# Second feed-forward layer of a two-layer network: tiles gathered by indices from one-hot products, weights put on at the tiles' end, last of the shared expert behind the tiles

## The chip, the cores and the metric

The kernel runs on one core of a Trainium2 chip. The metric is the device time of one execution in microseconds (us), median of the runs. Nothing is shared with another core.

## The reference, cut to what matters

The input has 16 batches of 128 tokens with 256 features, 2048 tokens in all. Two layers follow each other, each an attention and a feed-forward part with a gate. The change lies in the feed-forward part of the second layer:

```python
logits = x @ gate_w.T                       # x: 2048 x 256, normalised; 8 experts
probs = softmax(logits)
routing_weights, selected = top_k(probs, 2)
routing_weights = routing_weights / routing_weights.sum(-1)
out = (silu(x @ shared_gate.T) * (x @ shared_up.T)) @ shared_down.T      # 352 hidden
y_e = (silu(x @ expert_gate[e].T) * (x @ expert_up[e].T)) @ expert_down[e].T   # 176 hidden
out = out + sum over the two chosen e of routing_weight * y_e
x = x + tanh(g_ffn[1]) * out
```

Each token has two pairs of token and expert, so there are 4096 pairs. Everything is computed in float32.

## The kernel before, in words

The work of each engine is a program of its own, written out by hand; engines wait for each other by semaphores, and each engine works its list off in order. So the order of the lines in a function is the order on that engine.

The 4096 pairs are sorted by expert and cut into tiles of 128 rows, of which there are at most 39, so that each tile belongs to one expert. DVE computes the routing in `route1_steps` (L1423 to L1565): the two best experts of each token, for each pair its place in the sorted order (`SI1`), for each tile its expert (`ETi`), and the weights (`w1`). The places need counts over all tokens, and those are products on PE (`counts`, L1279), whose operand `C1` DVE makes in 16 small additions.

POOL then scatters the normalised rows to their places in a buffer `xe1` in HBM, 32 indirect DMAs of 128 rows (L1411); a row carries two more numbers, its token and its expert. In the first layer's attention SP fills this buffer with zeros (13 DMAs, `early_loads`, L1876), so that places without a pair hold zeros. SP loads the tiles from it one by one (L1706), four buffers ahead.

While that goes on PE computes the shared expert: 12 chunks of 512 tokens by 128, 128 or 96 hidden units (`shared_hidden`, L1257 for the gate and L1261 for the other factor), to which ACT applies Silu (L1369) and DVE the multiply (L1646), and 16 output blocks of 128 tokens (`shared_down`, L1275), which DVE adds to `X` (L1651). Only then come the tiles (L1302 on): for each the transposes (L1308), the first products with the expert's weights (L1316), the transposes of the hidden part (L1324) and the second products (L1333), interleaved over four tiles. ACT copies the transposed tile (L1374), applies Silu (L1379) and copies the result to SBUF (L1384); DVE multiplies (L1680), copies (L1688) and computes from the two extra numbers of a row where its result belongs (`DI`, L1673 and L1683). POOL scatters the result there (L1417), to `yt` in HBM. When all tiles are done SP loads `yt` in eight DMAs (L1713), DVE adds both results of a token, each times its weight, to `X` (L1693, L1696), and SP stores `X` (L1716).

## Time and profile before

| | us |
|---|---|
| median of 3 runs (lowest, highest) | 839.47 (838.81, 840.45) |
| profiled execution | 845.94 |
| its span | 843.8 |
| busy: PE, DVE, ACT, POOL | 677.3, 527.4, 375.2, 321.0 |
| granted TensorE clock, mean over the span | 0.922 |

The span is one profiled execution, and the times of the rows below are its times, from the span's start. The second layer's feed-forward part begins at about 625 us with DVE's routing; its tiles start at 718.71 and end at 818.27. A busy time says how long an engine had an instruction in work; the chain of waits says which work, followed back from the end, each step was released by.

### The profile page before, as it was taken

What the parts mean: (1) busy time and instruction counts of PE and PEld (TensorE: products, weight loads), DVE (VectorE), ACT (ScalarE), POOL (GpSimd) and SP (SyncE); (2) the same over time, 40 slices, a digit from 0 to 9 for tenths busy, and PEclk for the clock granted to TensorE, in tenths of its full rate; (3) what the DMA queues carried; (4) which work ended last, traced back from release to release, by engine and by line L of the source; (5) the groups of instructions that cost most, each with busy time, mean ns of one, the idle gap of its engine ahead of it and who ended that gap; (6) DMA issues with size and microseconds to landing.
All of it is one profiled execution on the core that took longest, in us unless ns stands there. A gap on an engine that the chain in (4) does not pass through costs nothing.

```text
span 843.8 us, 13705 instructions
## 1 busy us (share of the span) xinstructions
PE 677.3 (80%) x4734; PEld 359.4 (43%) x4735; DVE 527.4 (63%) x1292; ACT 375.2 (44%) x625; POOL 321.0 (38%) x339
## 2 busy tenths in 40 slices
PE   0589999999999997779177787799888469999970
PEld 0133333333333466666033343344334246677750
DVE  2479989888894894342597677878556012233326
ACT  1028787877785543334245455566221000333330
POOL 1643544534011005543876666521003730233440
PEclk9999999999999999889659899999988869999995
DMA  7425545566313504975478878631001220233318
GB/s 184 116 53 140 153 115 143 152 176 158 109 43 93 174 12 84 181 173 157 115 181 189 196 179 201 150 97 45 16 1 48 102 76 0 76 100 100 94 53 298
DMA packets 107181, 99.90 MB, mean 118 GB/s; under 512 B 22285, under 2 KB 93226, under 8 KB 106858
## 3 DMA queue, kind: packets, MB, share of 16 engines
q1 hardware_dynamic: 97162, 74.35, 32.2%
q0 software_dynamic: 8016, 21.54, 11.4%
q10 hardware_dynamic: 1936, 3.15, 1.4%
q8 instruction: 38, 0.62, 0.3%
q14 instruction: 29, 0.24, 0.1%
HBM read 46.42 MB, written 23.14 MB: 82 GB/s over the span
## 4 chain that ended last, share of the span: by engine, by line
PE 48%; DVE 14%; issue 12%; POOL 11%; another core or an unknown queue 4%; DMA 4%; SPq 3%; ACT 2%; POOLq 0%; ACTq 0%; DVEq 0%
PE O L350 9%; PE S L314 8%; POOL spare L205 6%; PE ST L1316 6%; DVE mx L461 3%; POOL QKc L214 2%; PE M L1333 2%; PE ST L322 2%; PE S L1333 2%; PE ST L1257 2%; PE M L398 2%; POOL QKs L223 2%; PE M L392 1%; PE ST L779 1%
## 5 line engine op out<-in xcount | busy, mean ns | idle before, releaser
L461 DVE TENSOR_REDUCE mx<-S 128x2 f32<-128x512 f32 x384 | 250.4, 684 | 56.3 <-PE S L314 54.0
L247 ACT ACTIVATE PX<-ST 128x1024 f32<-128x1024 f32 x192 | 196.2, 1023 | 106.6 <-PE ST L322 95.2
L314 PE MATMUL S<-QS 62*128 62x256 bf16 (+1 forms) x768 | 153.7, 296 | 41.0 <-DVE mx L461 21.7
L322 PE MATMUL ST<-QS 64*128 64x256 bf16 (+1 forms) x768 | 144.1, 282 | 17.2 <-DMA QS<-mxT 17.2
L350 PE MATMUL O<-PX,VA 128*32 128x256 f32 x1536 | 124.3, 397 | 0.1
L314 PEld LDWEIGHTS S<-QS 62*128 62x128 bf16 (+1 forms) x768 | 50.2, 99 | 154.8 <-DVE mx L461 88.5
L205 POOL DMA_INDIRECT spare<-ye,GI x64 | 67.3, 1051 | 30.0 <-SPq L1865 14.4
L1417 POOL DMA_INDIRECT yt<-QKc,DI x39 | 37.9, 972 | 99.2 <-ACT QKc L1384 92.5
L322 PEld LDWEIGHTS ST<-QS 64*128 64x128 bf16 (+1 forms) x768 | 54.3, 98 | 34.1 <-DMA QS<-mxT 20.3
L622 POOL DMA_INDIRECT PX<-xn,TI x32 | 33.6, 1049 | 63.8 <-DVE spare L1002 44.1
L186 POOL TENSOR_TENSOR X<-X,rd 128x256 f32<-128x256 f32 x16 | 11.6, 726 | 113.0 <-ACT rd L255 113.0
L1316 PE MATMUL ST<-EGU,Cb 128*128 x156 | 53.9, 469 | 0.3 <-ACT Cb L1374 0.3
L214 POOL TENSOR_TENSOR QKc<-QKc,QKs 128x512 f32<-128x512 f32 x32 | 37.5, 1172 | 43.7 <-ACT QKs L287 42.3
L350 PEld LDWEIGHTS O<-PX,VA 128*32 128x32 f32 x1536 | 30.6, 108 | 42.4 <-issue 40.7
L1411 POOL DMA_INDIRECT xe<-spare,SI x32 | 31.3, 977 | 33.2 <-DVE tl L1535 23.8
L1257 PE MATMUL ST<-QS,SG 128*128 128x512 f32 (+1 forms) x48 | 26.7, 684 | 16.1 <-DVE QS L1646 16.1
L223 POOL TENSOR_TENSOR QKs<-QKc,QKs 128x512 bf16<-128x512 f32 x32 | 37.1, 1160 | 3.1 <-ACT QKs L290 1.5
L1369 ACT ACTIVATE QS<-ST 128x512 f32<-128x512 f32 (+1 forms) x12 | 7.0, 595 | 70.2 <-remote 36.0
L190 POOL TENSOR_TENSOR rs<-ve,mhalf 128x1 f32<-128x1 f32 x32 | 18.1, 566 | 49.7 <-DVE ve L453 48.5
L376 PE MATMUL M<-Xn,Wq 128*128 128x256 f32 x32 | 13.5, 510 | 24.7 <-POOL Xn L194 22.9
L1316 PEld LDWEIGHTS ST<-EGU,Cb 128*128 128x128 f32 x156 | 27.2, 194 | 9.2 <-issue 1.1
L239 ACT ACTIVATE OS<-O 128x512 f32<-128x512 f32 x48 | 28.1, 585 | 3.0 <-PE O L350 3.0
(280 smaller groups left out, 1120.1 us busy)
## 6 DMA issues: line engine op xcount, KB each, us to landing
QS<-QKs SPq DMA_DIRECT2D x192, 128.0 KB
xe<-spare SPq DMA_DIRECT2D x13, 387.0 KB
PX<-xe SPq DMA_DIRECT2D x39, 129.0 KB
Cb<-in_ctx SPq DMA_DIRECT2D x32, 128.0 KB, 3.4
EGU<-in_ew SPq DMA_DIRECT2D x16, 256.0 KB, 4.3
on<-OS SPq DMA_DIRECT2D x32, 128.0 KB
ye<-QKc SPq DMA_DIRECT2D x32, 128.0 KB
QS<-yt SPq DMA_DIRECT2D x8, 512.0 KB, 9.6
```

The lines of the kernel that those rows point to most:

```text
L205: e.indirect_dma_start(out=M["GA"][b7 % 2][:, T * k:T * k + T], out_offset=None, in_=M["ye_d"], in_offset=bass.IndirectOffsetOnAxis(ap=M[" ...
L214: e.tensor_tensor(Q[:, :, :], Q[:, :, :], part_of(S, 0), ALU.subtract).then_inc(A.res1, 1)
L223: e.tensor_tensor(part_of(S, 2), Q[:, :, :], part_of(S, 1), ALU.subtract).then_inc(A.res2, 1)
L247: e.activation(M["PX"][pair % 4][:, :], M["ST"][pair % 2][:, :], ACT.Exp, scale=A.scale).then_inc(A.exp, 1)
L314: got = e.matmul(M["S"][n % 2][:, 256 * a:256 * a + 256], QS[:, 0, 128 * a:128 * a + 128], QS[:, 1, :], start=True, stop=True)
L322: got = e.matmul(M["ST"][(NP * t + k // 2) % 2][:, 512 * u + 256 * a:512 * u + 256 * a + 256], QS[:, 1, 128 * a:128 * a + 128], QS[:, 0, : ...
L350: got = e.matmul(M["O"][32 * u:32 * u + 32, 256 * (quad % 2):256 * (quad % 2) + 256], M["VA"][b % 2][:, a, 4 * quad + u, :], M["PX"][pair ...
L461: e.tensor_reduce(M["mx"][b % 2][:, :, A.row_of_max(head)], M["S"][n % 2][:, :].rearrange("p (a s) -> p a s", a=2), AX.X, ALU.max, negate= ...
L1257: got = e.matmul(gate[0:size, :], M["SG"][:, a, lo:lo + size], XT[:, a, 512 * g:512 * g + 512], start=(a == 0), stop=(a == 1))
L1316: got = e.matmul(BK[3 + 2 * (j % 2)][:, 0:2 * I1], M["XeT1"][j % 2][:, 128 * a:128 * a + 128], M["EGU"][:, bass.ds(expert[j], 1), a, :], s ...
L1333: got = e.matmul(BK[1 if j % 2 else 7][:, 0:T], M["HT1"][j % 2][0:HALF, 128 * a:128 * a + 128], M["ED"][:, bass.ds(expert[j], 1), a, :], s ...
L1417: e.indirect_dma_start(out=M["yt_d"], out_offset=bass.IndirectOffsetOnAxis(ap=M["DI"][:, i % 4:i % 4 + 1], axis=0), in_=M["YE"][i % 4][:, ...
```

## The change

The buffer `xe1`, the zero fill, the scatter and the loads of the tiles are gone. SP stores the normalised rows in the order of the tokens to `xn1` in HBM at the end of the second attention (`ffn1_sp_meanwhile`), and behind each row the token's two weights (2048 pieces of 8 bytes). POOL gathers the rows of a tile from there by a list of indices (`TI1`), eight tile buffers ahead. The list is the inverse of the places: DVE splits each place into tile and row, makes a one-hot matrix over rows (`OC1`) and one over tiles (`RT`), multiplies the latter by a number of the pair (`RR1`), and PE multiplies them, 32 products of 128 by 128 by 78 (`table`). From the result DVE computes the gather list, the target list `DI1` of all tiles at once, and two masks (`K0n`, `K1n`) that say which of the row's two weights counts. DVE picks the weight of each row of a tile (`WS`), and ACT puts it on in the copy of the result. The counts work in bf16 with two wide additions in place of the 16 small ones.

Of the shared expert chunks 0 to 8 and output blocks 0 to 7 stay ahead of the tiles; blocks 8 to 11, chunks 9 to 11 and blocks 12 to 15 stand behind the last tile. The results are added at the end without a weight, two batches at once (`results_added`), loaded in 16 DMAs.

```diff
+AHEAD, DOWN = 3 * len(SHARED), 2 * GB
...
     def shared_down(g):
-        w.wait_ge(G.hu, len(SHARED) * (g + 1))
+        w.wait_ge(G.hu, turn(len(SHARED) * g + 2) + 1)
         for b in range(GB):
             n = GB * g + b
             w.wait_ge(G.fx, n - 1)
+            if n >= DOWN:
+                w.wait_ge(G.ey, NT)
...
-        w.wait_ge(G.dve, G.at["C"])
-        e.matmul(BK[0][:, 0:NB * E1], M["before"][:, :], flat(M["A1"]), start=True, stop=False)
-        e.matmul(BK[0][:, 0:NB * E1], M["ones"][:, :], M["C1"][:, 0:NB, :].rearrange("p b e -> p (b e)"),
-                 start=False, stop=True)
-        e.matmul(BK[0][:, NB * E1:NB * E1 + E1], M["ones"][:, :], M["C1"][:, NB, :], start=True, stop=True).then_inc(G.pos, 1)
-    for k in range(1, 3):
-        shared_hidden(e, w, G, M, 0, k)
+        w.wait_ge(G.dve, G.at["S4"])
+        before = BK[0][:, 0:NB * E1]
+        e.matmul(before, M["beforeh"][:, :], M["A1"][:, E1:E1 + NB * E1], start=True, stop=False)
+        for b in range(1, NB, 4):
+            e.matmul(before[:, E1 * b:NB * E1], M["onesh"][:, :], M["A4"][:, 0:E1 * (NB - b)], start=False, stop=(b + 4 > NB))
+        for b in range(3, NB, 4):
+            got = e.matmul(BK[0][:, NB * E1:NB * E1 + E1], M["onesh"][:, :], M["A4"][:, E1 * b:E1 * b + E1],
+                           start=(b == 3), stop=(b == NB - 1))
+        got.then_inc(G.pos, 1)
+    def table(q):
+        w.wait_ge(G.dve, G.at["OH", q])
+        w.wait_ge(G.rp, 1)
+        for n in range(16 * q, 16 * q + 16):
+            got = e.matmul(BK[0][:, 0:2 * NT], M["OC1"][:, n, :], M["RR1"][:, n, :, :].rearrange("p v i -> p (v i)"),
+                           start=(n == 0), stop=(n == UNITS - 1))
+        got.then_inc(G.tab, 1)
+    shared_hidden(e, w, G, M, 1, 2)
     counts()
-    for k in range(3):
-        shared_hidden(e, w, G, M, 1, k)
-    for g in range(NGRP):
-        shared_down(g)
-        if g + 2 < NGRP:
-            for k in range(3):
-                shared_hidden(e, w, G, M, g + 2, k)
+    shared_hidden(e, w, G, M, 3, 4, 5, 6, 7)
+    table(0)
+    table(1)
+    shared_down(0)
+    shared_hidden(e, w, G, M, 8)
+    shared_down(1)
...
+    w.wait_ge(G.dve, G.at["KF"])
...
-            w.wait_ge(G.ldx[i % 4], G.base + 16 * (i // 4 + 1))
+            w.wait_ge(G.gx[i % 8], G.gx0[i % 8] + 16 * (i // 8 + 1))
...
+    shared_down(2)
+    shared_hidden(e, w, G, M, 9, 10, 11)
+    shared_down(3)
...
+    w.wait_ge(G.dve, G.at["R"])
+    e.activation(M["RR1"][:, :, 1, :], M["RT"], ACT.Copy, scale=M["pcol"][:, 0:1]).then_inc(G.rp, 1)
+    activated(*range(6, AHEAD))
...
+            e.activation(M["YE"][j % 4][:, :], BK[1 if j % 2 else 7][:, 0:T], ACT.Copy,
+                         scale=M["WS"][:, j % TILES:j % TILES + 1]).then_inc(G.ey, 1)
+    activated(*range(AHEAD, len(SHARED) * NGRP))
...
-    w.wait_ge(M["w_z"], 16 * ZEROS + 16)
-    w.wait_ge(G.dve, G.at["SI"])
-    w.wait_ge(G.xn, NB)
-    for b in range(NB):
-        for k in range(K1):
+    w.wait_ge(G.row, G.row0 + 16 * NGRP)
+    w.wait_ge(G.wrow, G.wrow0 + 16)
+    w.wait_ge(G.dve, G.at["TI"])
+    for i in range(NT + TILES + 3):
+        if i < NT:
+            w.wait_ge(G.tp, NB // 2 + i - TILES + 1)
+            w.wait_ge(G.dj, i - TILES + 1)
             e.indirect_dma_start(
-                out=M["xe1_d"], out_offset=bass.IndirectOffsetOnAxis(ap=M["SI1"][:, b, k:k + 1], axis=0),
-                in_=M["XN1"][:, b, :], in_offset=None, bounds_check=NT * P - 1, oob_is_err=False).then_inc(G.scat, 16)
-    for i in range(NT):
-        w.wait_ge(G.dj, i + 1)
-        w.wait_ge(G.ey, i + 1)
-        e.indirect_dma_start(
-            out=M["yt_d"], out_offset=bass.IndirectOffsetOnAxis(ap=M["DI"][:, i % 4:i % 4 + 1], axis=0),
-            in_=M["YE"][i % 4][:, :], in_offset=None, bounds_check=NB * C * K1 - 1, oob_is_err=False
-        ).then_inc(G.sty[i % 4], 16)
+                out=M["XE1"][i % TILES], out_offset=None, in_=M["xn1_d"],
+                in_offset=bass.IndirectOffsetOnAxis(ap=M["TI1"][:, i:i + 1], axis=0),
+                bounds_check=NB * C - 1, oob_is_err=False).then_inc(G.gx[i % 8], 16)
+        j = i - TILES - 3
+        if j >= 0:
+            w.wait_ge(G.ey, j + 1)
+            e.indirect_dma_start(
+                out=M["yt_d"], out_offset=bass.IndirectOffsetOnAxis(ap=M["DI1"][:, j:j + 1], axis=0),
+                in_=M["YE"][j % 4][:, :], in_offset=None, bounds_check=NB * C * K1 - 1, oob_is_err=False
+            ).then_inc(G.sty[j % 4], 16)
...
-    for b in range(NB):
-        last()
-        step(e.tensor_tensor(Cn[:, b + 1, :], Cn[:, b, :], A[:, b, :], ALU.add))
-        if b % 4 == 3:
-            yield
-    G.at["C"] = done[0]
...
+    step(e.tensor_tensor(M["RT"], io[:, 0:NT].unsqueeze(1).to_broadcast([P, UNITS, NT]), each_of(ti, NT), ALU.is_equal))
+    G.at["R"] = done[0]
...
+    step(e.tensor_tensor(M["RR1"][:, :, 0, :], M["RT"], M["unit"][:, :].unsqueeze(2).to_broadcast([P, UNITS, NT]), ALU.mult))
+    yield
+    at = io[:, 0:P].unsqueeze(1).to_broadcast([P, 16, P])
+    for q in range(2):
+        step(e.tensor_tensor(M["OC1"][:, 16 * q:16 * q + 16, :], at, each_of(ci, P)[:, 16 * q:16 * q + 16, :], ALU.is_equal))
+        G.at["OH", q] = done[0]
...
+    tab = M["BK"][0]
+    w.wait_ge(G.tab, G.tab0 + 2)
+    step(e.tensor_scalar(M["DIf"][:, :], tab[:, 0:NT], float(-C), float(UNITS * C), ALU.mult, ALU.add))
+    last()
+    step(e.tensor_tensor(M["DI1"][:, :], M["DIf"][:, :], tab[:, NT:2 * NT], ALU.add))
+    last()
+    step(e.tensor_scalar(M["TI1"][:, :].bitcast(I32), M["DI1"][:, :].bitcast(I32), NB * C - 1, None, ALU.bitwise_and))
+    G.at["TI"] = done[0]
+    step(e.tensor_scalar(M["K0n"][:, :], tab[:, 0:NT], NB + 0.5, None, ALU.is_gt))
+    step(e.tensor_scalar(M["K1n"][:, :], tab[:, 0:NT], NB + 0.5, None, ALU.is_lt))
+    G.at["KF"] = done[0]
...
+    def results_added(*pairs):
+        for n in pairs:
+            xb, y = M["X"][:, 2 * n:2 * n + 2, :].rearrange("p b t -> p (b t)"), M["YT"][n]
+            w.wait_ge(G.ldy[n], G.ldy_from[n] + 16 * K1)
+            e.tensor_tensor(y[:, 0:2 * T], y[:, 0:2 * T], y[:, 2 * T:4 * T], ALU.add).then_inc(G.x, 1)
+            w.wait_ge(G.x, 2 * n + 1)
+            w.wait_ge(G.fx, 2 * n + 2)
+            e.tensor_tensor(xb, xb, y[:, 0:2 * T], ALU.add).then_inc(G.x, 1)
...
+    for n, count in enumerate((8, 3, 3, 9, 7, 3, 2, 1)):
+        routed(count)
         shared_hidden(n)
     for _ in steps:
         pass
-    for n in range(4, 6):
-        shared_hidden(n)
-    for g in range(NGRP):
-        for b in range(GB):
-            shared_added(GB * g + b)
-        if g + 2 < NGRP:
-            for k in range(3):
-                shared_hidden(3 * (g + 2) + k)
+    shared_added(0)
+    shared_hidden(8)
+    shared_added(1)
...
+            e.tensor_scalar(ws, x[:, T:T + 1], M["K0n"][:, i:i + 1], None, ALU.mult).then_inc(G.di, 1)
...
+            e.scalar_tensor_tensor(out=ws, in0=x[:, T + 1:T + 2], scalar=M["K1n"][:, i:i + 1], in1=ws,
+                                   op0=ALU.mult, op1=ALU.add).then_inc(G.dj, 1)
...
-    for n in range(NB):
-        xb, y = M["X"][:, n, :], M["YT"][n // 8][:, 512 * (n % 8):512 * (n % 8) + 512]
-        w.wait_ge(G.ldy[n // 2], G.ldy_from[n // 2] + 16)
-        w.wait_ge(G.dve, G.at["w"])
-        e.scalar_tensor_tensor(out=xb, in0=y[:, 0:T], scalar=M["w1"][:, n, 0:1], in1=xb,
-                               op0=ALU.mult, op1=ALU.add).then_inc(G.x, 1)
-        w.wait_ge(G.x, 2 * n + 1)
-        e.scalar_tensor_tensor(out=xb, in0=y[:, T:2 * T], scalar=M["w1"][:, n, 1:2], in1=xb,
-                               op0=ALU.mult, op1=ALU.add).then_inc(G.x, 1)
+    shared_added(2)
+    results_added(0, 1)
+    shared_hidden(9)
+    results_added(2)
+    shared_hidden(10)
+    results_added(3)
+    shared_hidden(11)
+    results_added(4, 5)
+    shared_added(3)
+    results_added(6, 7)
...
+    def store(*groups):
+        for g in groups:
+            w.wait_ge(G.xn, GB * g + GB)
+            e.dma_start(M["xn1_d"].rearrange("(b p) t -> p b t", p=P)[:, GB * g:GB * g + GB, 0:T],
+                        M["XN1"][:, GB * g:GB * g + GB, :]).then_inc(G.row, 16)
+    def at(n):
+        if n == NB:
+            store(0, 1)
+        if n == NB + 1:
+            store(2)
+        if n == NB + 2:
+            store(3)
...
-    w.wait_ge(G.scat, 16 * NB * K1)
     w.wait_ge(G.dve, G.at["w"])
-    for i in range(NT):
-        w.wait_ge(G.tp, NB // 2 + i - 3)
-        w.wait_ge(G.di, i - 3)
-        e.dma_start(M["XE1"][i % 4], M["xe1_d"][P * i:P * i + P, :]).then_inc(G.ldx[i % 4], 16)
+    e.dma_start(M["xn1_d"].rearrange("(b p) t -> p b t", p=P)[:, :, T:ROW], M["w1"][:, :, :]).then_inc(G.wrow, 16)
     for u in range(4):
         w.wait_ge(G.sty[u], 16 * len(range(u, NT, 4)))
-    w.wait_ge(G.fd, NB)
-    yt = M["yt_d"].rearrange("(b c k) t -> c b (k t)", c=P, k=K1)
+    yt = M["yt_d"].rearrange("(k b c) t -> c k b t", c=P, k=K1)
     for n in range(NB // 2):
-        to = M["YT"][n // 4][:, 1024 * (n % 4):1024 * (n % 4) + 1024].rearrange("p (b t) -> p b t", b=2)
-        e.dma_start(to, yt[:, 2 * n:2 * n + 2, :]).then_inc(G.ldy[n], 16)
+        to = M["YT"][n].rearrange("p (k b t) -> p k b t", k=K1, b=2)
+        for k in range(K1):
+            e.dma_start(to[:, k, :, :], yt[:, k, 2 * n:2 * n + 2, :]).then_inc(G.ldy[n], 16)
     for n in range(NB // 2):
-        w.wait_ge(G.x, 4 * n + 4)
+        w.wait_ge(G.x, 2 * n + 2)
...
-            if n < ZEROS:
+            if n == 0:
```

POOL's list, the end of it, before: L1390 belongs to the normalisation, L1411 is the scatter of the rows, L1417 that of the results.

```order
193 L190 TENSOR_TENSOR rs<-ve,mhalf 128x1
194 L214 TENSOR_TENSOR QKc<-QKc,QKs 128x512
195 L223 TENSOR_TENSOR QKs<-QKc,QKs 128x512
196 L1390 TENSOR_TENSOR frs<-fve,mhalf 128x4 x4
197 L1411 DMA xe<-spare,SI 4992x258 x32
198 L1417 DMA yt<-QKc,DI 4096x256 x39
```

The same place after: L1462 gathers a tile (`xn` by `TI` into the row buffer `PX`), L1469 scatters a result.

```order
196 L1439 TENSOR_TENSOR frs<-fve,mhalf 128x4 x4
197 L1462 DMA PX<-xn,TI 128x258 x12
198 L1469 DMA yt<-QKc,DI 4096x256
199 L1462 DMA PX<-xn,TI 128x258
200 L1469 DMA yt<-QKc,DI 4096x256
201 L1462 DMA PX<-xn,TI 128x258
202 L1469 DMA yt<-QKc,DI 4096x256
203 L1462 DMA PX<-xn,TI 128x258
204 L1469 DMA yt<-QKc,DI 4096x256
```

The block of 32 scatters has gone; 12 gathers stand first, and then gather and scatter alternate up to the last gather, with 12 scatters behind it.

PE's list ahead of the tiles, before: the last eight output blocks (L1275), then the register loads of the tiles' experts (L1300).

```order
1494 L1275 MATMUL M<-SDn,QS 128x256 x3
1495 L1275 MATMUL S<-SDn,QS 128x256 x3
1496 L1275 MATMUL M<-SDn,QS 128x256 x3
1497 L1275 MATMUL S<-SDn,QS 128x256 x3
1498 L1275 MATMUL M<-SDn,QS 128x256 x3
1499 L1275 MATMUL S<-SDn,QS 128x256 x3
1500 L1275 MATMUL M<-SDn,QS 128x256 x3
1501 L1275 MATMUL S<-SDn,QS 128x256 x3
1502 L1300 TENSOR_LOAD ETi x2
1503 L1301 ISA x4
```

The same place after: L1276 and L1280 are the chunk, L1318 the table, L1296 the output blocks.

```order
1481 L1318 MATMUL S<-spare,RL 128x78 x32
1482 L1296 MATMUL M<-SDn,QS 128x256 x3
1483 L1296 MATMUL S<-SDn,QS 128x256 x3
1484 L1296 MATMUL M<-SDn,QS 128x256 x3
1485 L1296 MATMUL S<-SDn,QS 128x256 x3
1486 L1276 MATMUL ST<-QS,SG 96x512 x2
1487 L1280 MATMUL ST<-QS,SP 96x512 x2
1488 L1296 MATMUL M<-SDn,QS 128x256 x3
1489 L1296 MATMUL S<-SDn,QS 128x256 x3
1490 L1296 MATMUL M<-SDn,QS 128x256 x3
1491 L1296 MATMUL S<-SDn,QS 128x256 x3
1492 L1334 TENSOR_LOAD ETi x2
```

The table stands where chunk 8 would start; of the 16 output blocks 8 are left ahead of the loads, and of the 12 chunks 9.

PE's list behind the tiles, before: it ends with the last tile's second products (L1333).

```order
1885 L1324 MATMUL ST<-ident,Xn 88x128 x2
1886 L1333 ISA
1887 L1333 MATMUL S<-EDs,on 128x256
1888 L1333 ISA
1889 L1333 MATMUL S<-EDs,on 128x256
1890 L1333 ISA
1891 L1333 MATMUL M<-EDs,on 128x256
1892 L1333 ISA
1893 L1333 MATMUL M<-EDs,on 128x256
```

After: behind them (L1368) stand four blocks, three chunks and four blocks.

```order
1884 L1296 MATMUL M<-SDn,QS 128x256 x3
1885 L1296 MATMUL S<-SDn,QS 128x256 x3
1886 L1296 MATMUL M<-SDn,QS 128x256 x3
1887 L1296 MATMUL S<-SDn,QS 128x256 x3
1888 L1276 MATMUL ST<-QS,SG 128x512 x2
1889 L1280 MATMUL O<-QS,SP 128x512 x2
1890 L1276 MATMUL ST<-QS,SG 128x512 x2
1891 L1280 MATMUL ST<-QS,SP 128x512 x2
1892 L1276 MATMUL ST<-QS,SG 96x512 x2
1893 L1280 MATMUL O<-QS,SP 96x512 x2
1894 L1296 MATMUL M<-SDn,QS 128x256 x3
1895 L1296 MATMUL S<-SDn,QS 128x256 x3
```

Eight output blocks and three chunks have moved behind the last tile.

DVE's list behind the last tile, after: L1740 adds an output block, L1748 adds two results of a token, L1751 adds them to `X`, L1734 is the multiply of a chunk.

```order
827 L1748 TENSOR_TENSOR spare<-spare 128x512
828 L1751 TENSOR_TENSOR X<-X,spare 128x512
829 L1748 TENSOR_TENSOR spare<-spare 128x512
830 L1751 TENSOR_TENSOR X<-X,spare 128x512
831 L1734 TENSOR_TENSOR QS<-O,QS 128x512
832 L1748 TENSOR_TENSOR spare<-spare 128x512
833 L1751 TENSOR_TENSOR X<-X,spare 128x512
834 L1734 TENSOR_TENSOR QS<-ST,QS 128x512
835 L1748 TENSOR_TENSOR spare<-spare 128x512
836 L1751 TENSOR_TENSOR X<-X,spare 128x512
837 L1734 TENSOR_TENSOR QS<-O,QS 96x512
838 L1748 TENSOR_TENSOR spare<-spare 128x512
```

Before, 32 weighted additions (L1693 and L1696 in turn) stood here and nothing else; now blocks, pairs of batches and multiplies alternate.

## Rows read from the trace of the kernel before

**Rows 1.** Page, part 4: share of the span by engine, chain that ended last.

```profile
PE 48%; DVE 14%; issue 12%; POOL 11%; another core or an unknown queue 4%; DMA 4%; SPq 3%; ACT 2%; POOLq 0%; ACTq 0%; DVEq 0%
```

**Rows 2.** Busy time by stage, 1 core (x: instructions).

```profile
638.00:690.00 52.00, 34.49 (x90) 17.93 (x89) 13.42 (x35) 3.57 (x6) 31.28 (x32) 0.80 0.27 91
719.00:819.00 100.00, 98.94 (x468) 72.44 (x466) 33.46 (x154) 38.39 (x117) 36.30 (x38) 0.98 0.29 89
```

**Rows 3.** Timeline of PE: start, us, instruction, wait.

```profile
637.62 0.80 PE L1281 MATMUL S<-PX,before 128*128 128x128 f32 x2 [2.52 <-DVE PX L1489]
```

**Rows 4.** Chain of waits in order of time, 637 to 720: start, us, what.

```profile
639.40 3.78 PE ST L1257 x4
643.18 2.24 PE O L1261 x4
...
651.20 11.74 another core or an unknown queue
...
662.98 5.64 another core or an unknown queue
...
669.24 16.22 another core or an unknown queue
...
686.08 2.28 another core or an unknown queue
...
702.40 1.72 PE ST L1257 x4
...
705.84 1.30 PE M L1275 x6
...
716.23 2.48 issue
718.71 0.45 PE S L1308 x2
```

**Rows 5.** Waits, 640 to 720: us in total, times, longest.

```profile
ACT QS L1369 <- remote: 36.0, 3, 17.4
```

**Rows 6.** Timeline of POOL, the scatters, first and last of 32.

```profile
643.06 1.09 POOL L1411 DMA_INDIRECT xe<-spare,SI  x1 [23.77 <-DVE tl L1535]
644.46 0.99 POOL L1411 DMA_INDIRECT xe<-spare,SI  x1 [0.30 <-issue]
...
682.81 0.97 POOL L1411 DMA_INDIRECT xe<-spare,SI  x1 [0.30 <-issue]
```

**Rows 7.** Timeline of all engines behind the last tile.

```profile
817.24 1.03 PE L1333 MATMUL M<-EDs,on 88*128 x4
...
819.93 0.97 POOL L1417 DMA_INDIRECT yt<-QKc,DI  x1 [0.30 <-issue]
822.16 4.78 SPq L1713 DMA_DIRECT2D QS<-yt  x8
826.42 0.48 DVE L1693 SCALAR_TENSOR_TENSOR X<-QS,w,X 128x256 f32<-128x256 f32 x1 [9.64 <-DMA QS<-yt]
...
840.70 0.48 DVE L1696 SCALAR_TENSOR_TENSOR X<-QS,w,X 128x256 f32<-128x256 f32 x1
```

**Rows 8.** Lines L982, L745, L926: ns min/median/max, first and last start.

```profile
L982 DVE TENSOR_TENSOR spare<-iota,spare x1: 2293/2293/2293, 306.0 to 306.0; 128x2048 bf16<-128x2048 f32 x1
...
L745 PE MATMUL M<-OS,PX x64: 193/193/203, 317.5 to 320.9; 128*128 128x64 bf16 x64
...
L926 DVE TENSOR_TENSOR spare<-spare x2: 693/693/693, 283.4 to 293.2; 128x512 f32<-128x512 f32 x2
```

**Rows 9.** Line L622, the gathers of layer 0: ns min/median/max.

```profile
L622 POOL DMA_INDIRECT PX<-xn,TI x32: 992/998/1905, 322.7 to 375.0; - x32
```

**Rows 10.** Groups of 626 to 844: busy us, mean ns, idle before.

```profile
L1417 POOL DMA_INDIRECT yt<-QKc,DI x39 | 37.9, 972 | 99.2 <-ACT QKc L1384 92.5 <-DVE DI L1683 3.9 <-issue 2.8
```

**Rows 11.** Chain of waits, 322 to 358, during the gathers of layer 0.

```profile
341.79 1.87 another core or an unknown queue
```

238 lines of the change are left out of this document (136 added, 102 removed).

## The prediction

> **What bounds the kernel now.** I read the page's chain of waits by engine first: PE carries 48% of it, and "another core or an unknown queue" has 4%, which on one core is a wait that no engine in the profile explains [rows 1]. All of these 4% are met again in one place. The busy table by stage shows it: from 638 to 690 us, while POOL issues its 32 scatters, PE is busy for only 34.49 us of 52, at a granted clock of 0.80, whereas in the tile loop it is busy for 98.94 us of 100 [rows 2]. So the second feed-forward layer has two limits: in the tile loop PE itself, and ahead of it something else.
>
> The chain of waits in order of time says what. The counts go to PE at 637.62 [rows 3] and the tile loop starts at 718.71 [rows 4]: 81.1 us. PE's own work in between is nine chunks of the shared expert at 2 x 1.72 = 3.44 us, 16 output blocks at 1.30, the counts at about 1.8 (637.62 to the 639.40 at which the next chunk starts) and the register loads at 2.48 [rows 3, 4]: 31.0 + 20.8 + 1.8 + 2.5 = 56.1. The other 25 us are lost. The reader is to see where: the first chunk takes 3.78 + 2.24 instead of 3.44 (the granted clock is low there), and then come four pieces that no engine explains, 11.74 + 5.64 + 16.22 + 2.28 = 35.9 us [rows 4]. They are not all loss, since PE worked on in parts of them. The list of waits names the sufferer: ACT, whose Silu of a shared chunk started 36.0 us late in three waits although PE had finished the chunk [rows 5]. In time these waits coincide with the scatters: 32 indirect DMAs from 643.06 to 683.78, 1.28 us apart, with only 0.30 us between one and the next [rows 6]; the last unexplained piece ends at 688.36, 4.6 us after POOL has stopped, and nothing like it follows. In the tile loop, with one indirect DMA of 0.97 us per tile of about 2.5 us, there is none.
>
> After the tiles comes a tail: PE ends at 818.27, the last scatter is issued at 819.93, the results are loaded from 822.16 on, DVE adds them from 826.42 to 841.18, and the span ends at 843.8 [rows 7]: 25.5 us.
>
> **The change, part by part.**
> *Ahead of the tiles.* The scatter of 32 rows, its wait for DVE's list of positions and the 39 loads behind it go. The counts reach PE earlier: the chain of 16 small additions is replaced by two additions, with one more multiply of a chunk ahead; I take 636.05 for 637.62. After them stand, on PE, chunks 3 to 7 (17.2 us, and the first up to 2.6 us dearer as now), so that these end at about 656.6. DVE meanwhile has the routing and the new tables: an equality of 32 x 39 elements and a product of the same size (1248 elements each; by 2.29 us for 2048 an estimate of 1.4 us each), two one-hot matrices at 2.29 us, five multiplies at about 0.69 (the row of 128x512), and some thirty steps of 0.2 to 0.5. The last multiply ahead of the table has to wait for chunk 7 (656.6), and behind it stand five steps for the tiles' experts and the three that make the indices: about 660.3. The 32 table matmuls lie in front of that; the 64 of layer 0 start within 3.4 us (317.5 to 320.9), waits included, so 32 cost 1.7 us at most, and I take 1.3 [rows 8].
> PE then goes on with the first four output blocks (the third waits for DVE's addition, which is queued behind the index steps until 660.5), chunk 8 and four more blocks: 663.7, 667.1, 672.3; with 2.5 us of register loads the first tile starts at 674.8. In the form of a sum: 6 chunks 20.6 + 8 blocks 10.4 + counts 0.8 + table 1.3 + loads 2.5 + some 3.1 of cold clock and waiting = 38.7 from 636.05. Against 718.71 this is 43.9 us earlier. What is late next would be the gathered rows: POOL's first gather starts at 660.3, and by the layer-0 gathers (0.99 to 1.91 us, median 1.00, plus 0.30 between two) [rows 9] eight have been issued by 671, so the first rows are there some 8 us ahead of need. If the indices came 8 us later, they would begin to cost.
> The normalised rows are stored by SP, four stores of 512 KB, in the last part of layer 1's attention, and the weights (2048 pieces of 8 bytes) behind them. Behind the stores SP has the last small transfers of the attention. I take 0, since that part has other work on every engine; from below it is 0, from above 2.4 us, four issues at the 0.60 us that each of the results' loads takes on SP (4.78 us for eight [rows 7]), if the last attention blocks were to wait for all of them. The zero fill of 13 x 387 KB in layer 0's attention goes; I take 0: DMA has 4% of the whole chain [rows 1], most of it in other stages, so a gain of 1 us is as much as I allow.
>
> *The tiles.* PE's work per tile is unchanged: 718.71 to 818.27 is 99.6 us, 2.49 us per tile at 39 tiles and the pipeline's ends [rows 4, 7]. ACT's copy gets a scale: at most 0.1 us on an engine that is idle for more than half of a tile. DVE keeps two small instructions for two. POOL is what changes: now it issues one indirect DMA per tile, afterwards one gather and one scatter, 2 x 1.28 = 2.57 us per tile against PE's 2.49 [rows 6, 10], over the 27 tiles in which both alternate. That leaves POOL 27 x 0.08 = 2.2 us behind, which eight row buffers and four result buffers absorb. So I take 0. If the buffers did not cover it, the price would be those 2 us.
>
> *Behind the tiles.* Four blocks, chunks 9 to 11 and four blocks are now behind PE's last tile, 10.4 + 10.3 = 20.7 us of PE work. Counted from PE's last tile instruction: blocks 5.7, chunk 9 at 9.2, chunk 10 at 12.6; the results' loads can start at about +3.9 as now, and the first pair of batches is there at +8.1 [rows 7]. DVE's two additions of 128x512 take 0.69 each [rows 8]; chunk 11 waits for chunk 9's multiply, which stands behind the first two pairs, and ends at 16.1, its multiply at 16.9, pairs 4 and 5 at 19.7. The last four blocks wait in twos for DVE's additions and end at 22.9; the additions end at 23.4, the last two pairs at 26.3, and the last store takes 2.6 as now. That is +28.9 for +25.5: 3.4 us dearer. From below, were DVE never waiting for PE, it is 25; from above, with the loads in pieces half as large and twice as many issues, 33.
>
> Sum: -43.9 + 0 + 3.4 = -40.5. The profiled execution took 845.94 (span 843.8), 6.47 over the median of the three runs, 839.47. By its terms the new time is 805.4, and with the same distance the median is 799.
>
> **The rivals.**
> *A. The stall is not the scatters' doing and stays.* The four pieces lie in the stretch where the shared expert's chunks are handed from PE to ACT to DVE, and these chunks stay. For it: the waiting engine is ACT, which shares no data with the scatters, and no record ties the two. Against it: the lateness begins about 11 us into the series and ends with it, and later chunks are prompt (chunks 9 to 11 at 1.72 + 1.72 [rows 4]). It would leave up to all of the 25 us: 799 + 25 = 824, or 812 if half stays beside the gathers.
> The Trainium skill, in "SBUF — State Buffer" (section "Who interferes with whom"), speaks for this rival: a DMA never contends with a compute engine, PE and ACT never wait on anyone, and only DVE and GpSimd share a port pair. By it ACT's 36.0 us would have another origin and 824 would be the time. The trace agrees only in part: the shared pair can explain a late DVE, but it is ACT that is late, and only while POOL issues.
>
> *B. The late hand-offs come back inside the tile loop; this is the one that ends slower.* If indirect DMAs issued without pause make hand-offs late, the change has more of them: 78 for 71, and from 660 on POOL is issuing nearly without pause, 27 x 2.57 = 69 us in the tile loop and 10 us ahead of it. Now 40.7 us of issuing cost 25 us, 0.62 us per us. At that rate 79 us cost 49: 799 + 49 = 848. It decides from 40.5/79 = 0.51 us lost per us of issuing, which is a tile period of 4.0 instead of 2.49 us over the 27 tiles. Against it: POOL's queue runs dry as soon as PE is late, so the series breaks itself; and layer 0's tiles have gathers at the same 1.3 us distance, with one piece of 1.87 us in the chain there, 19 us into the series [rows 9, 11]. For it: that piece exists. At that mild rate (1.87 in 19 us, 0.1) it is 8 us, and between the two rates a wide field: 807 to 830 for the mild form.
>
> *C. The tail or the loads cost more.* If the loads of 256 KB in 1 KB pieces land later, or PE pays at each of its four restarts behind a wait what the first chunk after the counts paid (6.02 for 3.44, 2.6 us [rows 4]), the tail costs 4 to 12 us more: 803 to 811.
>
> **How the numbers follow.** Forecast (stall gone, tile loop at 2.49 us): 0.54, with its own range of 794 to 806. A: 0.11. B mild: 0.17; B in full: 0.10. C: 0.08. Faster by over 0.2% (1.7 us, about what a measurement of this kernel can tell from no change) are the forecast, A, B mild and C, less a little: 0.89; B in full is mostly slower, 0.08, and in between lies 0.03. The range that leaves out at most 2 in 10 reaches from 789, the lower bounds of the tail and of the zero fill with a 6 us distance to spare, to 830, the upper end of A and of mild B.
>
> **What would show it.** Right: no unexplained pieces between the counts and the first tile, the first tile near 675 us, PE busy above 95% in the tile loop with a period near 2.49 us, and about 29 us from PE's last tile to the end. The stall was not the scatters' if ACT's Silu still waits for nothing that the profile explains before the tiles. B is right if such waits stand between tiles and POOL's gathers and scatters run 1.28 us apart meanwhile. C is right if DVE waits for loads, or PE's last chunks take more than 3.44 us. The prediction is wrong in its main step if the tile loop starts later than about 685 or takes more than 105 us.

## The result, and the profile after

The changed kernel takes 814.59 us (median of 10 runs, 809.46 to 820.40); the kernel before, run beside it, 840.73 us (median of 10, 838.81 to 846.25). The ratio is 0.9682, with a 95% interval of 0.9650 to 0.9713: 3.2% faster, 26 us. The forecast was 799, with a range of 789 to 830. So the direction was right and the gain was two thirds of the 40.5 us forecast. The profiled execution took 816.63 us (span 814.8, granted clock 0.944); against the 845.94 of before that is 29.3 us less.

The page's chain by engine shows at once what has gone: "another core or an unknown queue" had 4% [rows 1] and has 0%.

```profile
PE 54%; issue 13%; DVE 13%; POOL 12%; SPq 3%; DMA 3%; ACT 2%; POOLq 0%; another core or an unknown queue 0%; ACTq 0%; DVEq 0%
```

The chain of waits after, in order of time, from the counts (L1305) to the first tile (L1343). Columns: start, us, what.

```profile
634.25 0.23 PE S L1305
...
634.70 3.48 PE ST L1276 x4
...
653.67 1.18 PE S L1318 x32
...
668.93 2.55 issue
671.49 0.42 PE S L1343 x2
```

The counts start at 634.25, the table's 32 products take 1.18 us, the loads of the experts' numbers 2.55, and the first tile starts at 671.49. The four unexplained pieces of before [rows 4] have no counterpart. Only the first chunk behind the counts is still slow at first (3.48 for 1.72).

The loop over the tiles is read here from the first transposes' first start to the second products' last start (both at the row's end). Before, L1308 and L1333:

```profile
L1308 PE MATMUL S<-ident,PX x40: 270/274/421, 718.7 to 811.3; 128*128 128x128 f32 x40
...
L1333 PE MATMUL M<-EDs,on x80: 377/379/382, 725.7 to 817.9; 88*128 x80
```

After, L1343 and L1368:

```profile
L1343 PE MATMUL S<-ident,PX x40: 270/274/421, 671.5 to 779.0; 128*128 128x128 f32 x40
...
L1368 PE MATMUL M<-EDs,on x80: 377/379/478, 678.6 to 785.6; 88*128 x80
```

Before it is 718.7 to 817.9, 99.2 us; after it is 671.5 to 785.6, 114.1 us: 14.9 us more for the same products. The busy table of the changed kernel shows where they lie. Columns: from and to, us; then busy us (x: instructions) of PE, PE's weight loads, DVE, ACT and POOL; granted clock; busy share of the DMA engines; GB/s.

```profile
636.00:671.00 35.00, 32.94 (x127) 18.68 (x125) 20.83 (x45) 4.92 (x7) 8.06 (x8) 0.97 0.14 31
672.00:764.00 92.00, 82.48 (x363) 58.56 (x362) 28.23 (x122) 31.77 (x91) 59.36 (x59) 0.94 0.26 77
764.00:786.00 22.00, 21.95 (x105) 16.11 (x103) 7.80 (x32) 9.20 (x26) 9.49 (x10) 1.00 0.16 53
```

While POOL both gathers and scatters (672 to 764) PE is busy for 82.48 of 92 us (90%); in the last part, where POOL only scatters, for 21.95 of 22. Before it was 98.94 of 100 over the whole loop [rows 2].

Behind the tiles (PE's last tile instruction, the loads, the first and the last addition):

```profile
784.92 1.03 PE L1368 MATMUL M<-EDs,on 88*128 x4
...
789.95 9.15 SPq L1829 DMA_DIRECT2D spare<-yt  x16
...
793.39 0.69 DVE L1748 TENSOR_TENSOR spare<-spare 128x512 f32<-128x512 f32 x1 [0.89 <-DMA spare<-yt]
...
811.52 0.69 DVE L1751 TENSOR_TENSOR X<-X,spare 128x512 f32<-128x512 f32 x1
```

From the end of PE's last tile instruction, 785.95, to the span's end, 814.8, there are 28.9 us, against 25.5 before [rows 7]. So 47.2 us were gained ahead of the tiles, 14.9 lost in them and 3.4 behind them: 28.9 us, the difference of the two profiles but for 0.4.

How a loss inside the loop looks. Timeline of the changed kernel near 690 us; on ACT's row the bracket says how long it had been idle and what is taken to have ended that:

```profile
686.03 1.03 PE L1368 MATMUL S<-EDs,on 88*128 x4
...
688.14 1.03 POOL L1462 DMA_INDIRECT PX<-xn,TI  x1 [0.30 <-issue]
...
690.26 0.47 ACT L1431 ACTIVATE QKc<-S,WS 128x256 f32<-128x256 f32 x1 [3.93 <-PE M L1368]
...
691.54 1.02 POOL L1469 DMA_INDIRECT yt<-QKc,DI  x1 [2.36 <-ACT QKc L1431]
...
692.86 1.03 POOL L1462 DMA_INDIRECT PX<-xn,TI  x1 [0.30 <-issue]
```

POOL issues without a break, gather (L1462) and scatter (L1469) in turn, 0.30 us between two. PE's second products (L1368) end at 687.06, and ACT's copy of them, which takes over within 0.1 us where nothing is lost (from 684.57 to 684.61, one tile earlier), starts at 690.26, after POOL has fallen silent at 689.17 for want of a result to scatter. The list of waits of the loop (total us, times, longest) has ACT's among these as "remote", that is, with no engine behind them:

```profile
ACT QKc L1431 <- remote: 7.9, 5, 3.6
```

### The profile page after: what moved, and what is told of

Read it like the earlier page. It is cut to its first block, busy times and chain, and to the rows that moved or that the text cites. A ratio compares the mean times of both kernels' runs of the same rounds, so it can differ in the third digit from the quotient of the medians.

```text
span 814.8 us, 13698 instructions
## 1 busy us (share of the span) xinstructions
PE 680.2 (83%) x4769; PEld 357.3 (44%) x4770; DVE 530.2 (65%) x1271; ACT 379.6 (47%) x626; POOL 329.6 (40%) x346
## 3 DMA queue, kind: packets, MB, share of 16 engines
q0 software_dynamic: 8352, 22.47, 12.9%
## 4 chain that ended last, share of the span: by engine, by line
PE 54%; issue 13%; DVE 13%; POOL 12%; SPq 3%; DMA 3%; ACT 2%; POOLq 0%; another core or an unknown queue 0%; ACTq 0%; DVEq 0%
PE O L351 10%; PE S L315 9%; PE ST L1351 6%; POOL spare L206 6%; DVE mx L462 3%; PE ST L1276 2%; PE M L1368 2%; PE S L1368 2%; POOL QKc L215 2%; PE ST L323 2%; POOL QKs L224 2%; PE M L399 2%; PE M L393 1%; SPq L157 1%; PE ST L780 1%
## 5 line engine op out<-in xcount | busy, mean ns | idle before, releaser
L351 PE MATMUL O<-PX,VA 128*32 128x256 f32 x1536 | 126.2, 402 | 0.1
L206 POOL DMA_INDIRECT spare<-ye,GI x64 | 66.8, 1044 | 30.9 <-SPq L1985 15.3
L1462 POOL DMA_INDIRECT PX<-xn,TI x39 | 39.8, 1019 | 66.6 <-DVE K1n L1651 39.7
L1351 PE MATMUL ST<-EGU,Cb 128*128 x156 | 55.9, 482 | 7.3 <-issue 4.8
L623 POOL DMA_INDIRECT PX<-xn,TI x32 | 33.1, 1035 | 61.4 <-DVE spare L1003 44.1
L351 PEld LDWEIGHTS O<-PX,VA 128*32 128x32 f32 x1536 | 30.9, 109 | 43.1 <-issue 41.4
L1469 POOL DMA_INDIRECT yt<-QKc,DI x39 | 39.2, 1006 | 25.2 <-ACT QKc L1431 14.5
L1779 DVE TENSOR_TENSOR Xn<-ST,Xn 128x176 f32<-128x176 f32 x20 | 6.8, 342 | 46.4 <-ACT Xn L1424 27.1
L1351 PEld LDWEIGHTS ST<-EGU,Cb 128*128 128x128 f32 x156 | 28.1, 201 | 17.6 <-issue 9.7
L377 PE MATMUL M<-Xn,Wq 128*128 128x256 f32 x32 | 13.5, 510 | 24.6 <-POOL Xn L195 22.9
L240 ACT ACTIVATE OS<-O 128x512 f32<-128x512 f32 x48 | 28.1, 585 | 3.0 <-PE O L351 3.0
L703 PE MATMUL ST<-QS,SU 128*128 128x512 f32 x64 | 28.7, 599 | 0.1
```

The lines of the kernel that those rows point to most:

```text
L206: e.indirect_dma_start(out=M["GA"][b7 % 2][:, T * k:T * k + T], out_offset=None, in_=M["ye_d"], in_offset=bass.IndirectOffsetOnAxis(ap=M[" ...
L351: got = e.matmul(M["O"][32 * u:32 * u + 32, 256 * (quad % 2):256 * (quad % 2) + 256], M["VA"][b % 2][:, a, 4 * quad + u, :], M["PX"][pair ...
L623: e.indirect_dma_start(out=M["GX"][x % GATHERS], out_offset=None, in_=M["xn_d"], in_offset=bass.IndirectOffsetOnAxis(ap=M["TI"][:, x:x + 1 ...
L1351: got = e.matmul(BK[3 + 2 * (j % 2)][:, 0:2 * I1], M["XeT1"][j % 2][:, 128 * a:128 * a + 128], M["EGU"][:, bass.ds(expert[j], 1), a, :], s ...
L1462: e.indirect_dma_start(out=M["XE1"][i % TILES], out_offset=None, in_=M["xn1_d"], in_offset=bass.IndirectOffsetOnAxis(ap=M["TI1"][:, i:i + ...
L1469: e.indirect_dma_start(out=M["yt_d"], out_offset=bass.IndirectOffsetOnAxis(ap=M["DI1"][:, j:j + 1], axis=0), in_=M["YE"][j % 4][:, :], in_ ...
```

## The experiments

Theory S: an unbroken series of indirect DMAs on POOL makes the hand-offs between PE, ACT and DVE late, some microseconds into it, until it ends. (A hand-off is the start of one engine on what another has just finished.) The rivals: the waits of before belong to the shared expert's own hand-offs (A), the bytes moved count (T), or a POOL that is always busy (P). Times are compared with the kernel before as it ran on the same chip. Single executions differ by up to 7 us in when the second layer's routing starts: where no fill was added, its first sum on DVE lies between 619 and 626 us, and two executions on one chip have 619.27 and 624.17. So stages are compared, not clock times.

**Before without the scatters.** Of the 32 scatters none is issued; a fill of the results' buffer with zeros is added in layer 0.

```diff
-    for b in range(NB):
-        for k in range(K1):
-            e.indirect_dma_start(out=M["xe1_d"], ...
```

> The kernel before with the 32 scatters of the normalised rows left out (the tiles then hold zeros, the scatters of the results drop all their rows, and a buffer of zeros is written once more in layer 0). Theory S (an unbroken series of indirect DMAs on POOL makes hand-offs between PE, ACT and DVE late): no unexplained waits between the counts and the first tile, PE's own 56 us plus a few of cold clock, so the first tile at 695 to 700 us of the profile instead of 718.7, and a median 18 to 25 us under before, about 816 to 822. Rival A (the waits belong to the shared expert's own hand-offs): the waits stay, first tile at 715 to 719, median 838 to 842.

826.16 us against 843.78 (ratio 0.9803, 0.9745 to 0.9862), 17.6 us less, just short of what S expected; the added fill may cost some of it, since routing starts at 630.7 in this profile, 4.5 us later than in that of before. The chain from the counts on has chunks and blocks only, at full speed but for the first (the pieces of PE between these rows are of the same two lengths):

```profile
643.89 3.68 PE ST L1257 x4
...
656.16 1.30 PE M L1275 x6
```

The first tile starts at 700.0, and the loop is 99.5 us:

```profile
L1308 PE MATMUL S<-ident,PX x40: 270/274/417, 700.0 to 792.9; 128*128 128x128 f32 x40
...
L1333 PE MATMUL M<-EDs,on x80: 377/379/382, 707.2 to 799.5; 88*128 x80
```

From the routing's first sum (630.71; 626.22 before) to the first tile there are 69.3 us, against 92.5: 23.2 us of waiting came from the scatters. A has fallen.

**Before with the scatters in groups.** All 32 scatters, but seven waits for PE's progress in between.

```diff
+    turns = {4: (G.gate, 6), 8: (G.fd, 3), 12: (G.up, 7), 16: (G.up, 9), 20: (G.fd, 8), 24: (G.gate, 11), 28: (G.fd, 9)}
     for b in range(NB):
         for k in range(K1):
+            if 2 * b + k in turns:
+                w.wait_ge(*turns[2 * b + k])
             e.indirect_dma_start(
```

> The kernel before with all its 32 scatters, but in groups of four (5.1 us) that wait for PE's next chunk or output block, so that a break of about 1 us stands between groups and the last scatter ends at about 690 instead of 684. Theory S with breaks: no unexplained waits or under 5 us of them, first tile at 696 to 703 (in a profile whose routing starts as before's), median 18 to 25 us under before. Rival (32 scatters cost the same however they are spaced): the waits stay near 36 us, first tile at 715 or later, median at or above before's.

816.23 us against 840.79 (ratio 0.9736, 0.9675 to 0.9797): 24.6 us less, from seven waits alone. PE is busy for all of the 35 us in which POOL issues 24 of its scatters, and the granted clock is 1.00, against 0.80 before [rows 2]:

```profile
643.00:678.00 35.00, 35.00 (x111) 20.33 (x110) 9.03 (x16) 4.16 (x7) 23.35 (x24) 1.00 0.26 91
```

```profile
L1308 PE MATMUL S<-ident,PX x40: 270/273/325, 689.2 to 780.3; 128*128 128x128 f32 x40
```

The first tile starts 69.6 us after the routing's first sum (619.61), as with no scatter at all. Not every wait made a break; four did (2.73, 0.81, 1.69 and 1.93 us between two DMAs). From 661.34 on twelve scatters follow each other, 0.30 to 0.39 us between two, and PE still loses nothing. Timeline of POOL in this run:

```profile
661.34 0.97 POOL L1414 DMA_INDIRECT xe<-spare,SI  x1 [1.69 <-PE ST L1261]
...
675.52 0.97 POOL L1414 DMA_INDIRECT xe<-spare,SI  x1 [0.30 <-issue]
```

**Before with two series of 16.** One wait in the middle.

```diff
     for b in range(NB):
+        if b == NB // 2:
+            w.wait_ge(G.fd, 5)
```

> The kernel before with its 32 scatters in two unbroken series of 16 (20.5 us each), the second behind the fifth output block, some 5 us after the first. If hand-offs become late from about the twelfth DMA of a series on and prompt again 3 to 4 us after its end, each series costs 4 to 8 us: first tile 76 to 86 us after the routing's first sum (92.5 before, 69.6 with groups of four), median 10 to 17 us under before. If any series over four or eight counted in full, as 0.6 us per us of issuing, the waits stay near 25 us and the median within 5 us of before.

829.77 us against 839.63 (ratio 0.9873, 0.9834 to 0.9913), 9.9 us less, at the lower edge of the 10 to 17 that S expected; the first tile is 81.4 us after the routing's first sum (706.7, 625.3), as S expected. The chain has two unexplained pieces beside the first series and one beside the second (there under "issue"); the first and the last scatter of the first series stand below it:

```profile
655.49 3.73 another core or an unknown queue
...
659.73 5.16 another core or an unknown queue
...
690.49 4.50 issue
```

```profile
642.14 1.09 POOL L1413 DMA_INDIRECT xe<-spare,SI  x1 [23.77 <-DVE tl L1537]
...
661.44 0.97 POOL L1413 DMA_INDIRECT xe<-spare,SI  x1 [0.30 <-issue]
```

The first series begins at 642.14, the lateness at 655.49, in the eleventh DMA; it is over at 664.89, 2.5 us after the series' end (662.41). In the second series, from 673.17 on, all hand-offs are prompt up to the thirteenth DMA (688.51); then DVE, done with one output block, takes the next at 694.45 instead of about 689.2, 1.1 us after the last scatter has left POOL (693.31).

**After with the tiles loaded by SP.** As many bytes by plain loads from SP, four tiles ahead; POOL only scatters.

```diff
-            e.indirect_dma_start(out=M["XE1"][i % TILES], out_offset=None, in_=M["xn1_d"], ...
+        e.dma_start(M["XE1"][i % TILES], M["xn1_d"][P * (i % NB):P * (i % NB) + P, :]).then_inc(G.gx[i % 4], 16)
```

> The changed kernel with the gathers of the tiles replaced by plain loads from SP of the same number of bytes (128 rows in token order, four tiles ahead; the rows are the wrong ones). POOL has one indirect DMA per tile instead of two. Theory S: the tile loop goes back from 114.5 to about 100 us, median about 800 (797 to 803). Rival T (the bytes moved beside the tiles make them slow, whoever issues them): loop 112 to 116, median 812 to 817.

797.69 us (ratio 0.9478, 0.9420 to 0.9536). The loop is 99.1 us, PE busy for 98.68 of 99, at 89 GB/s, more than the 77 of the changed kernel. T has fallen, and 797.69 is what the forecast of 799 had in mind.

```profile
L1343 PE MATMUL S<-ident,PX x40: 270/274/421, 666.5 to 759.0; 128*128 128x128 f32 x40
...
L1368 PE MATMUL M<-EDs,on x80: 377/379/382, 673.4 to 765.6; 88*128 x80
```

```profile
667.00:766.00 99.00, 98.68 (x466) 72.33 (x464) 35.60 (x153) 41.28 (x117) 35.95 (x37) 0.98 0.31 89
```

**After with the scatters' rows dropped.** The bound of the scatter is set to row 0, so POOL issues as before but hardly a row is written (zeros are filled in once more in layer 0).

```diff
-                in_=M["YE"][j % 4][:, :], in_offset=None, bounds_check=NB * C * K1 - 1, oob_is_err=False
+                in_=M["YE"][j % 4][:, :], in_offset=None, bounds_check=0, oob_is_err=False
```

> The changed kernel with the bound of the results' scatter set to row 0, so that POOL issues the same 78 indirect DMAs but nearly all rows of the 39 scatters are dropped and not written (the results are then zeros, from a buffer filled once more in layer 0). Theory S in the form that POOL's issuing is what counts: tile loop stays at 110 to 116 us, median 810 to 817. Theory S in the form that the transfers behind it count (descriptors waiting in the DMA engines): loop falls towards 100, median 798 to 804.

826.69 us, outside of both expectations as a total: with the added fill the routing starts at 637.65, 12.9 us later than in the changed kernel's profile (in an execution of 834.51 us, the longest of the five). The loop answers the question: 684.3 to 803.3, 119.0 us, at 36 GB/s. Half the bytes, and the loss is still there, larger if anything.

```profile
L1343 PE MATMUL S<-ident,PX x40: 270/274/421, 684.3 to 796.8; 128*128 128x128 f32 x40
...
L1368 PE MATMUL M<-EDs,on x80: 377/379/790, 691.5 to 803.3; 88*128 x80
```

```profile
685.00:803.00 118.00, 105.39 (x462) 74.41 (x463) 35.68 (x153) 40.37 (x116) 68.75 (x68) 0.94 0.15 36
```

**After with the tiles loaded by SP, and POOL busy with memsets.** In the place of the gather POOL does a memset of 128 x 1024.

```diff
+        if i < NT:
+            w.wait_ge(G.tp, NB // 2 + i - TILES + 1)
+            w.wait_ge(G.mo, i)
+            e.memset(M["RL"][:, 0:2, :], 0.0).then_inc(G.mo, 1)
```

> The kernel with the tiles loaded by SP (wrong rows, as in the earlier run) in which POOL does a memset of 128 x 1024 where its gather stood, so that POOL is about as busy as in the changed kernel but issues one indirect DMA per tile. Theory S (it is the issuing of indirect DMAs that makes hand-offs late): loop stays at about 99.5, median 797 to 801. Rival P (a POOL without pause, whatever it does, makes the others late): loop 108 to 116, median 807 to 816.

797.09 us (ratio 0.9489, 0.9435 to 0.9543), loop 99.2 us, with POOL about as busy as with gathers (39 memsets of 0.96 us; a gather takes 1.00 to 1.03). P has fallen as far as busy time goes; POOL does pause here for 0.55 us in each tile, so a POOL without any pause was not tried with other work.

```profile
L1462 POOL MEMSET RL<- 128x1024 f32 x39 | 37.6, 963 | 49.0 <-DVE K1n L1648 39.0 <-PE S L1343 8.4 <-PE ST L1343 0.7
```

```profile
L1343 PE MATMUL S<-ident,PX x40: 270/274/421, 666.5 to 759.1; 128*128 128x128 f32 x40
...
L1368 PE MATMUL M<-EDs,on x80: 377/379/382, 673.5 to 765.7; 88*128 x80
```

**After with every second gather left out** beyond the first eight tiles, which compute on older rows.

```diff
-        if i < NT:
+        if i < TILES or (i < NT and i % 2 == 0):
```

> The changed kernel in which, beyond the first eight tiles, every second gather is left out (those tiles compute on older rows). POOL has three indirect DMAs in two tiles, 3.9 of 5.0 us. Theory S with breaks: loop at 99 to 102, median 799 to 803. If each gather in the loop cost the same, half of the 15 us would stay: loop about 107, median 806 to 809.

798.15 us (ratio 0.9493, 0.9435 to 0.9551), loop 99.2 us: with one DMA and a half in a tile, and so pauses of about 0.8 us (two in two tiles), nothing is lost. The loss does not go by the number of gathers.

```profile
L1343 PE MATMUL S<-ident,PX x40: 270/274/418, 667.3 to 760.0; 128*128 128x128 f32 x40
...
L1368 PE MATMUL M<-EDs,on x80: 377/379/382, 674.3 to 766.5; 88*128 x80
```

**After with plain DMAs of POOL for the gathers.**

```diff
-            e.indirect_dma_start(out=M["XE1"][i % TILES], out_offset=None, in_=M["xn1_d"], ...
+            e.dma_start(M["XE1"][i % TILES], M["xn1_d"][P * (i % NB):P * (i % NB) + P, :]).then_inc(G.gx[i % 8], 16)
```

> The changed kernel in which POOL's 39 gathers are plain DMAs of 128 rows in token order (the wrong rows), issued from the same place in POOL's list, with the same buffers and waits. If it is the indirection (POOL's work on the list of indices) that makes hand-offs late: loop about 99 to 101 us, median 796 to 801. If any DMA issued by POOL counts: loop 110 to 117, median 810 to 817.

796.72 us (ratio 0.9493, 0.9453 to 0.9533), loop 99.0 us. This does not tell what it was meant to: a plain DMA takes POOL 0.56 us instead of 1.00, so that POOL waits for PE in each tile and its series are broken. Whether indirect DMAs alone have this effect stays open.

**After with all of the shared expert ahead of the tiles.**

```diff
-AHEAD, DOWN = 3 * len(SHARED), 2 * GB
+AHEAD, DOWN = 4 * len(SHARED), 4 * GB
```

(and the lists of PE and DVE accordingly: all chunks and blocks ahead, the eight pairs of batches at the end.)

> The changed kernel with the last three chunks and eight output blocks of the shared expert put back ahead of the tiles. By the sum of the prediction the first tile comes 20.7 us later (at about 692) and the tail falls from 28.9 to 25.5 or, as the additions of two batches at once are cheaper than the 32 weighted ones, to some 22.5: median 829 to 833. Theory S adds: the loss in the tile loop stays at about 15 us, as POOL's list beside the tiles is the same. Rival (the moved work was hidden ahead of the tiles under the wait for the indices and the gathers): first tile at 675 to 685, median 812 to 822.

830.68 us against 843.78 (ratio 0.9872, 0.9811 to 0.9932), as expected. The first tile starts 67.4 us after the routing's first sum (620.22), against 46.7 in the changed kernel (624.80): 20.7 us, the work moved, to the tenth. The loop is 114.3 us, so the loss is not tied to the tail's work. From the loop's last start to the span's end there are 25.6 us for 29.2. The move behind the tiles is worth about 17 us of the 26.

```profile
L1346 PE MATMUL S<-ident,PX x40: 270/274/421, 687.6 to 795.4; 128*128 128x128 f32 x40
...
L1371 PE MATMUL M<-EDs,on x80: 377/379/478, 694.6 to 801.9; 88*128 x80
```

**POOL's list spread.** 14 tile buffers instead of 8; eight gathers, a wait for PE's blocks, six gathers, a wait for the fourth tile, one gather, and then three gathers to four scatters.

```diff
+    for i in range(8):
+        gather(i)
+    w.wait_ge(G.fd, DOWN)
+    for i in range(8, TILES):
+        gather(i)
+    w.wait_ge(G.tp, NB // 2 + 4)
+    gather(TILES)
+    i = TILES + 1
+    for j in range(NT):
+        scatter(j)
+        if j % 4 != 3 and i < NT:
+            gather(i)
+            i += 1
```

> The changed kernel with 14 tile buffers instead of 8 and POOL's list spread: eight gathers, a wait for the output blocks ahead of the tiles, six gathers, and from the first scatter on three gathers to four scatters instead of one to one, so that POOL has seven indirect DMAs (9.2 us) in four tiles (10.0 us) and comes to rest for some 0.8 us in each of these rounds. Theory S with breaks (only a series without a break makes hand-offs late, and a short break starts it anew): tile loop 99 to 103 us, about 13 us under the changed kernel, median 799 to 804. Rival D (the share of time that POOL issues decides, 92% here against 100%): loop 108 to 114, median 808 to 815.

804.37 us against 840.79 (ratio 0.9583, 0.9538 to 0.9629): about 10 us under the changed kernel, whose ratio of 0.9682 (0.9650 to 0.9713) was taken on other chips; these intervals don't meet. That of the changed kernel's second measurement below (0.9599 to 0.9704) overlaps a little, but all six runs here (803.03 to 809.06) lie under all of the changed kernel's (809.46 to 820.40). So it beats both kernels. The loop is 105.5 us, between what S with breaks (99 to 103) and D (the share of time that POOL issues decides, 108 to 114) expected. The chain still has late pieces:

```profile
708.15 2.81 another core or an unknown queue
...
735.29 2.82 another core or an unknown queue
```

```profile
L1344 PE MATMUL S<-ident,PX x40: 270/274/421, 666.7 to 765.7; 128*128 128x128 f32 x40
...
L1369 PE MATMUL M<-EDs,on x80: 377/379/478, 673.9 to 772.2; 88*128 x80
```

In POOL's timeline the first of them lies in a series of seven DMAs from 701.00 to 709.95: the break that the list allows there was used up, as POOL was behind, and the next comes only when POOL waits 2.28 us for the late ACT.

**The spread list with four blocks back ahead of the tiles.**

```diff
-AHEAD, DOWN = 3 * len(SHARED), 2 * GB
+AHEAD, DOWN = 3 * len(SHARED), 3 * GB
-        if j % 4 != 3 and i < NT:
+        if j % 4 != 3 and j not in (9, 21) and i < NT:
```

(and three gathers instead of one ahead of the first scatter.)

> The kernel with the spread list of POOL and four of the output blocks (8 to 11) put back ahead of the tiles, so that three more gathers fit ahead of the first scatter and 22 instead of 24 are left beside 32 scatters. First tile 5.2 us later, tail about 3.3 us shorter (25.5, as the loads of the results then set it). Theory D in part (the share of time that POOL issues decides): the 6 us that the spread list still loses in the loop fall to 2 or 3, median 1 to 3 us under it, 801 to 804. If only the longest series counts and not the share, the loop stays at 105 and the median rises to 805 to 807.

811.03 us against 843.76 (ratio 0.9619, 0.9566 to 0.9672): no better than the spread list alone, with a higher median, though the intervals overlap, and above both ranges that were expected. The loop stayed at 104.9 us (671.2 to 776.1), as expected if only the longest series counts, and the tail did not shrink: 30.9 us from the loop's last start to the span's end, for 29.2. The chain shows why the four blocks were free behind the tiles. They lay in the time in which DVE waits for the results anyway; now PE's third chunk stands behind that wait, after 5.4 us in which PE stood still, and runs at a granted clock of 0.50 (3.73 us for 1.72):

```profile
781.91 4.78 DMA spare<-yt
...
788.79 3.73 PE ST L1277 x4
```

**The changed kernel once more**, beside the last one.

> The changed kernel unaltered, on the same chip as the run beside it. Loop 112 to 117 us, median 810 to 818.

814.66 us against 843.76 (ratio 0.9651, 0.9599 to 0.9704), as in the first measurement; its loop is 117.0 us (670.9 to 787.9), so the loss varies by some microseconds.

## Why the prediction was right or wrong, step by step

**Ahead of the tiles: right.** -43.9 us was forecast, -47.2 came (1.4 of it lie ahead of the routing's first sum, 626.22 before and 624.80 after). Of the unexplained 25 us 23.2 go when the scatters go, as the run without them shows; most of the rest is the slow start of the first chunk behind the counts, which the forecast kept and which stayed. The counts came 1.8 us earlier than I took them, the table cost 1.18 us for 1.3, and slow clock and waiting came to some 2.1 us for 3.1. One reading was wrong: the 36.0 us of ACT [rows 5] are the time that ACT stood idle, and for a part of it the next chunk was not yet ready. The three Silus behind these waits start 9.6, 16.2 and 2.3 us after both the chunk and ACT were ready, 28.1 us in all.

**The stores of the normalised rows and the zero fill: nothing was seen, but the profiles can't tell it finely.** Two kernels ran on one chip. The routing's first sum, with the zero fill and without the stores (before in groups), and the other way round (the spread list):

```profile
619.61 0.29 DVE L1463 TENSOR_REDUCE s<-pr 128x16 f32<-128x128 f32 x1 [0.20 <-ACT pr L1363]
```

```profile
620.06 0.29 DVE L1527 TENSOR_REDUCE s<-pr 128x16 f32<-128x128 f32 x1 [0.27 <-ACT pr L1411]
```

619.61 and 620.06 are 0.5 us apart. But one execution of a kernel differs from another by more: this sum lies at 619.61, 625.30 and 626.22 in three profiles with the list of before up to there, and from 619.27 to 624.80 in nine of the changed kernel and its variants. So the 0 is not contradicted, and a cost of one or two microseconds would not show.

**The tiles: this step failed.** "So I take 0", with 2 us as the price if the buffers did not cover POOL's 2.57 us per tile (2.65 came): 14.9 us were lost. By the prediction's own sign, a loop of more than 105 us (114.1), it is wrong in its main step, and PE was busy for 90% where over 95% was to show it right; only the range, which B and A had widened, held the time. I had costed POOL's list by its length alone, and the late hand-offs as a rival. What came is that rival (B) in its mild form, to which I had given 0.17, and 814.59 lies in the 807 to 830 that stood for it. Its rate is 14.9 us for the 27 alternating pairs at 2.65 us, 71.6 us of issuing: 0.21 us per us, between the 0.1 and the 0.62 that were the ends. The rival's first reason against itself, that the series breaks itself because POOL's queue runs dry when ACT is late, is what limited it: each loss ends with POOL waiting. The second reason, layer 0's one piece of 1.87 us [rows 11], should have weighed more, since it was the only row of a similar series beside tiles.

**Behind the tiles: right.** 3.4 us was forecast and 3.4 came, with the first pair of batches at +7.4 (8.1 forecast) and the last chunk's end at +16.3 (16.1).

**From profile to median.** I carried over the 6.47 us by which before's profile lay above its median; the changed kernel's profile lies 2.0 above its own. Of the 15.6 us between forecast and median the loop is 14.9 and this distance 4.4, less 3.3 for the earlier first tile, but for 0.4.

**Rival A** has fallen by the runs without and with spaced scatters. For it had spoken the rule of the Trainium skill, "SBUF — State Buffer" (section "Who interferes with whom"), that PE and ACT never wait on anyone. ACT's waits [rows 5] are gone when the same 32 DMAs are spaced: POOL's DMAs did make ACT late, and the measurement decides. DVE is late too: before, its multiply of the first late chunk starts at 676.43, 7.2 us after ACT's Silu of it has ended (669.24). **Rival C** did not come: DVE waited for loads twice, 2.4 us in all, but the tail took the 28.9 us of the forecast.

**What is shown and what stays open.** Shown: the lateness needs POOL to issue DMAs in a long series or nearly without pause. From a fresh start it begins in the eleventh DMA (before, and the first series of 16) or the thirteenth (the second; a series of twelve went free); in the loops, where only pauses of 0.6 to 2.4 us lie ahead of a series, five to eight sufficed. Single hand-offs still come through in the middle of a series, up to 16 us late; prompt ones return 1 to 5 us behind its end, and one wait of a microsecond or two in POOL's list resets it at least in part. Excluded: the bytes (89 GB/s without loss, 36 GB/s with it), a POOL that is merely busy, and the shared expert itself. A growing queue of transfers is unlikely: before, SP's first load, which waits for all scatters to land, was issued at 685.32, 1.5 us after the last scatter had left POOL (683.78, from [rows 6]).

```profile
685.32 1.76 SPq L1706 DMA_DIRECT2D PX<-xe  x4
```

Open: what in the chip delays the hand-offs, why ACT and DVE are hit and PE less, whether plain DMAs from POOL do it too, and whether the length of a series or the share of time in which POOL issues decides. The two went together in these runs: of POOL's time per tile 2.65 us in 2.49 lost 14.9 us, some 2.3 (the spread list) 6.3, and 2.0 (every second gather left out) nothing.

## What to carry to other kernels

A wait that no engine in the profile explains is a hint to look at what else runs at that moment and when it stops: here two POOL lists that were each off PE's path cost 23 and 15 us, and seven waits in the first gave back almost as much as the whole rewrite. When indirect DMAs must run beside a tight loop of other engines, put breaks into POOL's list, and count the issue time of a tile's DMAs against the tile's period: at 2.6 us in 2.5 it cost 15 us, at 2.3 some 6, at 2.0 nothing. Work of PE that is put behind the last tile is free as far as it lies under the wait for the results: of 20.7 us moved, 17 were gained.

## What the runs showed of the hardware that was not expected

In this layer an indirect DMA of 128 rows occupies POOL for about 1 us (0.97 to 1.09 in before and after) and the next follows 0.30 us later, whether its rows are written or dropped (0.98 to 1.02 in the run with dropped rows), while a plain DMA of the same rows takes 0.56 us. And the granted clock follows the late hand-offs: 0.80 in the stretch of the scatters [rows 2], 1.00 beside spaced ones. Of its two levels PE was thus at the lower one, 1.2 GHz, for a part of the stretch in which its work came late. The timeline of before divides the 25 us: PE stood still for 12.82 us up to 677.17 and for 4.49 up to 690.14; the four pieces right behind these two waits took 11.1 us, where 6.0 is usual (granted clock 0.50 from 677.2 to 680.7, 0.52 from 690.2 to 695.5); and 2.6 is the first chunk's slow start, most of it ahead of the first scatter. So some 5 of the 25 us are the slow clock behind the waits.
